# A transformer layer with a routed feed-forward part: the router as one stream, rows gathered by an inverse permutation, the up-projection from rounded products

## The chip, the cores and the metric

One core of a Trainium2 chip. The metric is device time in microseconds: the median of three runs is 1895.24 us (1878.23 to 1910.97).

## What is computed

The input is 2 batches of 2048 tokens of 256 channels. First a local attention is added to it, then the block of which this change touches the second half: a causal attention `y` with its projection, and a mixture of four experts, of which each token goes through one.

```python
x = x + y @ proj_w                       # x: the normalised rows that enter the block
h = layernorm(x, ln2_w, ln2_b)
expert_idx = argmax(h @ router_w)        # 4 experts
for e in range(4):                       # Dff = 1024
    gate, value = split(h @ expert_wv[e], 2)
    out += where(expert_idx == e, (gate * sigmoid(gate) * value) @ expert_proj[e], 0)
return x + out                           # and the sum with the rows ahead of the block
```

## The kernel before

The kernel is five phases, one after the other, with a barrier of all engines between them: local attention, projection for the causal attention, causal attention, router, experts. An engine works off its own list in order; semaphores order the engines among each other. The tokens are 32 tiles (`N`) of 128 rows.

The causal attention (`attend_causal`) matters here for three things. Its SyncE queue loads, in the background, the expert weights `WV` (all four experts, 64 KB a partition) and writes zeros from `ZR` over the buffer `xs_dram` (lines 891, 866). Its scores are made from operands of the type fp32r, called rounded here, of 48 or 49 rows, two products at a time on different rows of the array (lines 1023, 1066). In the trace each such product is one instruction; a product of fp32 operands is two (560 for 280 in line 1487).

The router (`router_phase`) is two passes over the tiles. In the first, TensorE transposes a tile of `yB` (1254) and multiplies it by the projection (1262), two tiles later; ScalarE copies the transposed tile (1196) and makes the normalised residual (1198); VectorE adds the two (1219) and takes statistics (1222). Once all 32 tiles have them, there is one square root and one reciprocal (1188, 1229), and the second pass begins: VectorE normalises (1232) and adds up the residual (1237), TensorE transposes (1254) and multiplies by the four router columns (1268), ScalarE scales and shifts in between (1202).

The expert phase (`expert_phase`) first turns logits into slots: tokens sorted by expert, each expert's share padded to whole tiles, 35 tiles (`NE`) in all. That is a chain of small instructions on VectorE (1403 to 1427) with two products between (1468, 1469). GpSimd then scatters each of the 32 tiles, row by row, into `xs_dram` (1368): 264 KB, the normalised row, the residual row and the token's number. SyncE waits for all 32 scatters and reads tile by tile back, three buffers deep (1360). The loop over the 35 tiles is TensorE's order: `up(j)` (1487, eight products of 512 columns), `rows_in(j + 1)` (transposes of the next tile, 1476), `down(j - 1)` (1509, eight products of 256 columns) and `hidden(j)` (eight transposes, 1499). Beside it ScalarE does the gate's silu (1386) and copies the transposed hidden tile (1390); VectorE multiplies gate and value (1457), copies and scales the next tile's input (1439) and adds the residual (1449); GpSimd scatters the finished rows into the output (1374), once VectorE's sum is there.

The first transposes of the router start at 1341.7 us, the first instructions of the expert phase at 1422.5 us, and the first scatter at 1430.8 us.

## Time and profile before

| what | value |
|---|---|
| median of 3 runs | 1895.24 us |
| profiled execution | 1892.9 us, span 1891.1 us |
| mean granted TensorE clock | 0.92 |
| TensorE busy | 1679.5 us (89%) |
| VectorE, ScalarE, GpSimd busy | 1147.0, 912.9, 141.4 us |
| up to the end of attention, about | 1336 us |
| router | 1336 to 1422 us |
| slots, scatter, read back | 1422 to 1477 us |
| expert tiles | 1477 to 1891 us |

The span is cut into stretches where the phases meet; the last three lines are those that the change touches. Clock is a share of 2.4 GHz: 0.50 is 1.2 GHz. "Busy" counts matmuls whose ends are modelled, so two that overlap are counted once, and a full TensorE can still run at half its clock.

### The profile page before, as it was taken

What the parts mean: (1) busy time and instruction counts of PE and PEld (TensorE: products, weight loads), DVE (VectorE), ACT (ScalarE), POOL (GpSimd) and SP (SyncE); (2) the same over time, 40 slices, a digit from 0 to 9 for tenths busy, and PEclk for the clock granted to TensorE, in tenths of its full rate; (3) what the DMA queues carried; (4) which work ended last, traced back from release to release, by engine and by line L of the source; (5) the groups of instructions that cost most, each with busy time, mean ns of one, the idle gap of its engine ahead of it and who ended that gap; (6) DMA issues with size and microseconds to landing.
All of it is one profiled execution on the core that took longest, in us unless ns stands there. A gap on an engine that the chain in (4) does not pass through costs nothing. (4 is left out here: it accounts for less than half of the span.)

```text
span 1891.1 us, 38699 instructions
## 1 busy us (share of the span) xinstructions
PE 1679.5 (89%) x15459; PEld 995.7 (53%) x15460; DVE 1147.0 (61%) x1735; ACT 912.9 (48%) x1783; POOL 141.4 (7%) x147
## 2 busy tenths in 40 slices
PE   5887778868999999999999999999780799999997
PEld 3554445534555555555555555554680466666664
DVE  4876779967578878787888878781361111122221
ACT  3553424412477777777777777768660111111111
POOL 1002023320000000000000000000005100000000
PEclk9989879965599999999999999999865899999999
DMA  4001013720133322220101102000606111111110
GB/s 138 3 2 46 3 45 124 210 100 26 42 102 97 103 89 96 76 66 5 58 24 45 37 17 64 5 5 10 192 1 240 60 41 32 35 35 34 34 36 20
DMA packets 84978, 113.33 MB, mean 60 GB/s; under 512 B 29089, under 2 KB 47009, under 8 KB 84290
## 3 DMA queue, kind: packets, MB, share of 16 engines
q1 hardware_dynamic: 79282, 96.96, 16.4%
q0 software_dynamic: 4368, 12.92, 1.8%
q8 instruction: 125, 2.05, 0.4%
q10 hardware_dynamic: 1152, 0.99, 0.2%
q14 instruction: 51, 0.42, 0.1%
HBM read 63.02 MB, written 47.87 MB: 59 GB/s over the span
## 5 line engine op out<-in xcount | busy, mean ns | idle before, releaser
L954 DVE TENSOR_REDUCE mxTB<-PS 128x2 f32<-128x1024 f32 (+3 forms) x640 | 665.7, 1064 | 177.1 <-PE PS L1023 91.8
L931 ACT ACTIVATE PRTB<-PS 128x512 f32<-128x512 f32 (+3 forms) x1280 | 610.2, 532 | 256.8 <-PE PS L1076 130.3
L1093 PE MATMUL PS<-PRTB,V 128*17 128x256 f32 (+4 forms) x4864 | 362.7, 371 | 1.5
L1487 PE MATMUL PS<-WV,xTD 128*128 x560 | 248.3, 596 | 0.9 <-DVE xTD L1439 0.9
L1457 DVE TENSOR_TENSOR uD<-sgD,PS 128x1024 f32<-128x1024 f32 x35 | 42.8, 1222 | 258.0 <-PE PS L1487 258.0
L1023 PE MATMUL PS<-stk 48*128 48x512 f32 (+3 forms) x640 | 168.3, 518 | 28.9 <-DVE mxTB L954 19.9
L1487 PEld LDWEIGHTS PS<-WV,xTD 128*128 128x128 f32 x560 | 104.5, 192 | 119.7 <-issue 119.7
L1023 PE MATMUL PS<-stk1TB 48*128 48x512 f32 (+3 forms) x640 | 148.1, 459 | 10.1 <-DVE mxTB L954 10.1
L1390 ACT ACTIVATE uTD<-PS 128x1024 f32<-128x1024 f32 x35 | 35.8, 1024 | 241.2 <-PE PS L1499 241.2
L1093 PEld LDWEIGHTS PS<-PRTB,V 128*17 128x17 f32 x4864 | 82.0, 96 | 125.7 <-issue 82.0
L1066 PE MATMUL PS<-stk 49*128 49x512 f32 (+3 forms) x640 | 146.6, 418 | 1.7 <-ACT PRTB L931 1.0
L1066 PE MATMUL PS<-stk1TB 49*128 49x512 f32 (+3 forms) x640 | 145.3, 405 | 0.7
L1023 PEld LDWEIGHTS PS<-stk 48*128 48x128 f32 x640 | 68.4, 207 | 145.3 <-issue 72.2
L1509 PE MATMUL PS<-WPD,uTD 128*128 x560 | 126.8, 379 | 1.2 <-ACT uTD L1390 1.2
L1023 PEld LDWEIGHTS PS<-stk1TB 48*128 48x128 f32 x640 | 59.6, 183 | 121.0 <-issue 74.1
L1509 PEld LDWEIGHTS PS<-WPD,uTD 128*128 128x128 f32 x560 | 103.7, 190 | 14.6 <-issue 1.9
L1386 ACT ACTIVATE sgD<-PS 128x1024 f32<-128x1024 f32 x35 | 35.8, 1024 | 141.1 <-PE PS L1487 141.1
L333 DVE STREAM_TRANSPOSE prA<-smA 32x1024 f32<-32x1024 f32 x64 | 79.1, 1236 | 18.5 <-PE PS L445 15.0
L1066 PEld LDWEIGHTS PS<-stk1TB 49*128 49x128 f32 x640 | 77.5, 186 | 23.4 <-ACT PRTB L931 12.2
L1076 PE MATMUL PS<-MKTB,HVTB 64*128 64x128 f32 x512 | 87.1, 309 | 0.0
L1066 PEld LDWEIGHTS PS<-stk 49*128 49x128 f32 x640 | 80.0, 200 | 8.8 <-ACT PRTB L931 7.1
L1364 POOL MEMSET XRM<- 128x480 f32 x1 | 0.5, 498 | 1017.7 <-POOLq L1131 1017.7
(156 smaller groups left out, 2035.6 us busy)
## 6 DMA issues: line engine op xcount, KB each, us to landing
ptB_dram<-PBPB SPq DMA_DIRECT2D x8, 2048.0 KB, 7.3
stk<-ptB_dram SPq DMA_DIRECT2D x192, 64.0 KB, 2.3
stk1TB<-ptB_dram SPq DMA_DIRECT2D x192, 64.0 KB, 2.3
xs_dram<-ZRTB SPq DMA_DIRECT2D x35, 264.0 KB, 2.2
xsD<-xs_dram SPq DMA_DIRECT2D x35, 264.0 KB, 2.7
WV<-wv_dram SPq DMA_DIRECT2D x32, 256.0 KB, 3.2
X<-x_dram SPq DMA_DIRECT2D x8, 512.0 KB, 9.1
x1d_dram<-X SPq DMA_DIRECT2D x8, 512.0 KB, 2.9
```

What stands on the lines that cost most here:

```text
L333: last = dve.transpose(pr[b, u, :, :, :, j, :].rearrange("p r i h q -> p r (i h) q"), e[b, :, 4 * CH * u:4 * CH * (u + 1), :])
L931: act.activation(PR[:, n % NP, off:QC], pS[n % 3][:, off:QC], ACT.Exp).then_inc(e_done, 1)
L954: dve.reduce_max(mx[:, q % 2, 2 * p:2 * p + 2, i, k], pM[n % 2][:, :, 0:width(c, i, k)], AX.X).then_inc(m_got, 1)
L1023: last = pe.matmul(out[:, x, 0:w], stk[g % NPAR][r, 0, p, qt * P:(qt + 1) * P], stk[g % NPAR][r, 1, p, k * QC:k * QC + w], start=True, sto ...
L1066: last = pe.matmul(pS[n % 3][:, off:QC], stk[g % NPAR][rows, 1, e // 2, kt * P:(kt + 1) * P], stk[g % NPAR][rows, 0, e // 2, c * QC + off: ...
L1076: pe.matmul(pS[(E * s + e) % 3][:, off:off + P], HV[rows, 1, :], MK[rows, 1, :], start=False, stop=True).then_inc(s_done, 1)
L1093: last = pe.matmul(pO[HD * j:HD * j + VW, cols], V[:, NT * b + kt, HG * hg + j, :], PR[:, (E * s + j) % NP, cols], start=r in BEGIN, stop= ...
L1386: act.activation(sg[:, :], pG[:, 0:F], ACT.Silu).then_inc(silu_done, 1)
L1390: act.activation(uT[:, j % 2, :, :], pU, ACT.Copy).then_inc(ut_ready, 1)
L1457: dve.tensor_tensor(u[:, :], sg[:, :], pG[:, F:2 * F], ALU.mult).then_inc(u_ready, 1)
L1487: last = pe.matmul(pG[:, k * QC:(k + 1) * QC], xT[:, j % 2, c, :], WV[:, bass.ds(e * (CH * 2 * F) + c * 2 * F + k * QC, QC)], start=(c == ...
L1509: last = pe.matmul(pD, uT[:, j % 2, f, :], WP[:, bass.ds(e * (F // P * C) + f * C, C)], start=(f == 0), stop=(f == F // P - 1))
```

## The change

Three parts. **Router.** The two passes become one loop: statistics, square root and reciprocal are taken for four tiles at a time, and a tile's second half (transposes back, scaling, routing) runs nine tiles behind its first half, with buffers of its own in PSUM (two for each direction instead of four in common). The residual sum moves from VectorE to GpSimd. Normalised and residual rows stand side by side in one tile `HR`, and SyncE stores them in token order to a buffer `rows`, four tiles (1 MB) at a time.

**Rows.** Instead of the scatter, the permutation is inverted: for each tile of tokens VectorE writes a one-hot of the place in a slot tile (`PL1`, 128 columns) and three tables of 35 columns (`TL1`: one-hot of the slot tile, times the row, times the token tile), and 32 accumulating products of the two give for each slot the token's number. GpSimd then gathers a slot tile's 128 rows of 2 KB with one indirect DMA, three buffers deep; after the third the gather `j + 3` is issued behind the output's scatter `j`. The zeroing of the buffer, its 35 stores in attention, and the token number in each row go away.

**Up-projection.** Weights and inputs are split in a rounded part and the rounded remainder. Each product of the up-projection becomes three products of rounded operands: remainder times rounded, rounded times remainder, rounded times rounded. The weights are split at the start of the phase, in eight pieces of 2048 columns: ScalarE rounds (8), GpSimd (3) and VectorE (5) subtract. For each tile ScalarE rounds the input (128x256) and VectorE subtracts.

The core of the diff:

```diff
@@ -888,9 +885,7 @@
             sp.dma_start(OT[:, 1, 0:2 * P].rearrange("p (x t) -> p x t", x=2), mask_q).then_inc(consts, 16)
             sp.dma_start(OT[:, 1, 2 * P:4 * P].rearrange("p (x t) -> p x t", x=2), mask_k).then_inc(consts, 16)
...
                 for kind, g, q in beside(s):
...
+        pT = [PS[:, i, 0:C].rearrange("p (c t) -> p c t", c=CH) for i in (0, 1)]
+        pH = [PS[:, i, 0:C].rearrange("p (c t) -> p c t", c=CH) for i in (2, 3)]
...
+            for k in range(NL):
+                t = slice(TC * k, TC * (k + 1))
+                sp.wait_ge(hn_ready, TC * (k + 1))
+                sp.wait_ge(res_ready, TC * (k + 1))
+                sp.dma_start(rows_out[:, t, :], HR[:, t, :]).then_inc(stored, 16)
+            sp.wait_ge(stored, 16 * NL)
+
+        @block.gpsimd
+        def _(pool):
+            for n in range(N):
+                pool.wait_ge(x1_loaded[n // TC], 16)
+                pool.wait_ge(y1_ready, n + 1)
+                pool.tensor_tensor(RES[:, n, :], RES[:, n, :], YY[:, n, :], ALU.add).then_inc(res_ready, 1)
...
+            for n in range(N + BACK):
+                k, i = divmod(n - BACK + 2, TC)
+                if i == 0 and 0 <= k < NL:
+                    act.wait_ge(var_ready, k + 1)
+                    t = slice(TC * k, TC * (k + 1))
+                    act.activation(sd[:, t], ve[:, t], ACT.Sqrt).then_inc(sd_ready, 1)
...
+                    act.activation(yT[:, n % NR, :, :], pT[n % 2], ACT.Copy).then_inc(T_ready, 1)
...
+                m = n - BACK
+                if m >= 0:
+                    act.wait_ge(h_done, m + 1)
+                    if m >= NR:
+                        act.wait_ge(l_done, m - NR + 1)
                     for c in range(CH):
-                        last = act.activation(yT[:, n % NR, c, :], pT[n % NR][:, c, :], ACT.Identity,
+                        last = act.activation(hT[:, m % NR, c, :], pH[m % 2][:, c, :], ACT.Identity,
                                               scale=mem.LNW[:, c:c + 1], bias=mem.LNB[:, c:c + 1])
-                    last.then_inc(T_ready, 1)
+                    last.then_inc(hT_ready, 1)
 
...
+            for s in range(N + TC + 1):
+                if s < N:
+                    dve.wait_ge(p_done, s + 1)
+                    dve.wait_ge(y0_ready, s + 1)
+                    dve.tensor_tensor(YY[:, s, :], pP[s % 2], YY[:, s, :], ALU.add).then_inc(y1_ready, 1)
+                if 0 <= s - 1 < N:
+                    dve.wait_ge(y1_ready, s)
+                    last = dve.bn_stats(st[:, s - 1, :], YY[:, s - 1, :])
+                if 0 < s <= N and s % TC == 0:
+                    t = slice(s - TC, s)
+                    link(last)
+                    for n in range(s - TC, s):
+                        last = dve.bn_aggr(mv[:, n, :], st[:, n, :])
+                    link(last)
+                    dve.tensor_scalar(ve[:, t], mv[:, t, 1], EPS, None, ALU.add).then_inc(var_ready, 1)
+                m = s - TC - 1
+                if m >= 0 and m % TC == 0:
+                    t = slice(m, m + TC)
+                    dve.wait_ge(sd_ready, m // TC + 1)
+                    link(dve.reciprocal(rs[:, t], sd[:, t]))
+                if 0 <= m < N:
+                    dve.tensor_scalar(H2[:, m, :], YY[:, m, :], mv[:, m, 0:1], rs[:, m:m + 1], ALU.subtract, ALU.mult)\
                        .then_inc(hn_ready, 1)
...
+                pe.wait_ge(y_loaded[n // TC], 16)
+                if n >= 2:
+                    pe.wait_ge(T_ready, n - 1)
                 for c in range(CH):
-                    last = pe.transpose(pT[n % NR][:, c, :], src[:, m, c * P:(c + 1) * P], mem.IDF[:, :])
+                    last = pe.transpose(pT[n % 2][:, c, :], YY[:, n, c * P:(c + 1) * P], mem.IDF[:, :])
                 last.then_inc(t_done, 1)
 
...
+            def transposes_back(m):
+                pe.wait_ge(hn_ready, m + 1)
+                if m >= 2:
+                    pe.wait_ge(hT_ready, m - 1)
                 for c in range(CH):
-                    last = pe.matmul(pL[:, E4 * n:E4 * (n + 1)], yT[:, (N + n) % NR, c, :], RW[:, c, :], start=(c == 0), stop=(c == CH - 1))
+                    last = pe.transpose(pH[m % 2][:, c, :], H2[:, m, c * P:(c + 1) * P], mem.IDF[:, :])
+                last.then_inc(h_done, 1)
...
+            def route(m):
...
+            for n in range(N + BACK + LAG):
                 if n < N:
                     transposes(n)
-                if n >= LAG:
+                if 0 <= n - LAG < N:
                     project(n - LAG)
-            for n in range(N + LAG):
-                if n < N:
-                    transposes(N + n)
-                if n >= LAG:
-                    route(n - LAG)
-
-
-def expert_phase(nc, PS, mem, wp, xs_dram, xs_tiles, out):
+                if 0 <= n - BACK < N:
+                    transposes_back(n - BACK)
+                if n - BACK - LAG >= 0:
+                    route(n - BACK - LAG)
+
...
+        LG, WL = mem.LG, mem.WV
+        WL32 = WL[:, :].bitcast(FP32)
+        WH = sb("WH", [P, E4 * CH * 2 * F], FP32R)
+        WH32 = WH[:, :].bitcast(FP32)
...
+
+        PL1 = uT[:, :, :, :].rearrange("p a f t -> p (a f t)").bitcast(BF16).rearrange("p (n t) -> p n t", t=P)
...
+            for i in range(POOL_PARTS):
+                pool.wait_ge(high_ready, i + 1)
+                pool.tensor_tensor(part(WL, i), part(WL32, i), part(WH32, i), ALU.subtract).then_inc(low_pool, 1)
+            pool.wait_ge(src_ready, 1)
+
+            def gather(j):
+                if j >= NX:
+                    pool.wait_ge(x_tr, j - NX + 1)
+                    pool.wait_ge(yo_ready, j - NX + 1)
+                pool.indirect_dma_start(xs[:, j % NX, :], None, rows, bass.IndirectOffsetOnAxis(ap=src[:, j:j + 1], axis=0))\
+                    .then_inc(xs_loaded[j % NX], 16)
+
+            for j in range(NX):
+                gather(j)
             for j in range(NE):
-                pool.wait_ge(dst_ready, j + 1)
                 pool.wait_ge(yo_ready, j + 1)
-
-                pool.indirect_dma_start(out, bass.IndirectOffsetOnAxis(ap=dst[:, j % 2:j % 2 + 1], axis=0),
+                pool.indirect_dma_start(out, bass.IndirectOffsetOnAxis(ap=dst[:, j:j + 1], axis=0),
                                         yo[:, j % 2, :], None, bounds_check=B * T - 1, oob_is_err=False)\
                     .then_inc(o_stored[j % 2], 16)
+                if j + NX < NE:
+                    gather(j + NX)
             for i in range(2):
...
+            for i in range(NPART):
+                act.activation(part(WH, i), part(WL32, i), ACT.Copy).then_inc(high_ready, 1)
+
+            def high(j):
+                act.wait_ge(xt_ready, j + 1)
+                if j >= 2:
+                    act.wait_ge(g_done, j - 1)
+                act.activation(xH[:, j % 2, :, :], xT[:, :, :], ACT.Copy).then_inc(xh_ready, 1)
+
+            high(0)
             for j in range(NE):
                 act.wait_ge(gate_done, j + 1)
                 if j:
                     act.wait_ge(u_ready, j)
                 act.activation(sg[:, :], pG[:, 0:F], ACT.Silu).then_inc(silu_done, 1)
+                if j + 1 < NE:
+                    high(j + 1)
                 act.wait_ge(ut_done, j + 1)
...
+            link(dve.tensor_copy(tilei[:, :], slotf[:, :]))
+            link(dve.tensor_scalar(tilei[:, :], tilei[:, :], 7, None, ALU.logical_shift_right))
+            link(dve.tensor_copy(tilef[:, :], tilei[:, :]))
+            link(dve.scalar_tensor_tensor(out=place[:, :], in0=tilef[:, :], scalar=-float(P), in1=slotf[:, :], op0=ALU.mult, op1=ALU.add))
+            link(dve.tensor_tensor(TL1[:, :, 0, :], mem.IOTA[:, 0:NE].unsqueeze(1).broadcast_to([P, N, NE]),
+                                   tilef[:, :].unsqueeze(2).broadcast_to([P, N, NE]), ALU.is_equal))
+            dve.tensor_scalar(TL1[:, :, 1, :], TL1[:, :, 0, :], mem.ROW[:, 0:1], None, ALU.mult).then_inc(one_hot, 1)
+            dve.tensor_tensor(TL1[:, :, 2, :], TL1[:, :, 0, :], mem.IOTA[:, 0:N].unsqueeze(2).broadcast_to([P, N, NE]), ALU.mult)\
+               .then_inc(one_hot, 1)
+            for k in range(TC):
+                t = slice(N // TC * k, N // TC * (k + 1))
+                dve.tensor_tensor(PL1[:, t, :], mem.IOTA[:, :].unsqueeze(1).broadcast_to([P, N // TC, P]),
+                                  place[:, t].unsqueeze(2).broadcast_to([P, N // TC, P]), ALU.is_equal).then_inc(one_hot, 1)
...
+            dve.wait_ge(inv_done, 1)
+            link(dve.tensor_copy(inv[:, :, :].rearrange("p a j -> p (a j)"), pI))
+            link(dve.scalar_tensor_tensor(out=tokf[:, :], in0=inv[:, 2, :], scalar=float(P), in1=inv[:, 1, :], op0=ALU.mult, op1=ALU.add))
+            dve.tensor_copy(src[:, :], tokf[:, :]).then_inc(src_ready, 1)
+            link(dve.scalar_tensor_tensor(out=dstf[:, :], in0=inv[:, 0, :], scalar=-float(B * T), in1=tokf[:, :], op0=ALU.mult, op1=ALU.add))
+            link(dve.tensor_scalar(dstf[:, :], dstf[:, :], float(B * T), None, ALU.add))
+            link(dve.tensor_copy(dst[:, :], dstf[:, :]))
+            for i in range(POOL_PARTS, NPART):
+                dve.wait_ge(high_ready, i + 1)
+                dve.tensor_tensor(part(WL, i), part(WL32, i), part(WH32, i), ALU.subtract).then_inc(low_ready, 1)
+
...
+                if j:
+                    dve.wait_ge(xh_ready, j)
+                    dve.wait_ge(xl_ready, j)
+                for c in range(CH):
+                    last = dve.tensor_scalar(xT[:, c, :], pX[:, c, :], mem.LNW[:, c:c + 1], mem.LNB[:, c:c + 1], ALU.mult, ALU.add)
+                last.then_inc(xt_ready, 1)
+
+            def low(j):
+                dve.wait_ge(xh_ready, j + 1)
                 if j >= 2:
                     dve.wait_ge(g_done, j - 1)
-                for c in range(CH):
-                    last = dve.tensor_scalar(xT[:, j % 2, c, :], pX[:, c, :], mem.LNW[:, c:c + 1], mem.LNB[:, c:c + 1],
-                                             ALU.mult, ALU.add)
-                last.then_inc(xt_ready, 1)
+                dve.tensor_tensor(xL[:, j % 2, :, :], xT[:, :, :], xH[:, j % 2, :, :].bitcast(FP32), ALU.subtract).then_inc(xl_ready, 1)
...
-                dve.tensor_tensor(dst[:, j % 2:j % 2 + 1], xs[:, j % NX, 2 * C:2 * C + 1], mem.SLOT[:, j:j + 1], ALU.add).then_inc(dst_ready, 1)
                 dve.tensor_tensor(yo[:, j % 2, :], pD, xs[:, j % NX, C:2 * C], ALU.add).then_inc(yo_ready, 1)
 
             xT_out(0)
+            low(0)
...
+                    low(j + 1)
...
+            for n in range(N):
+                if n % (N // TC) == 0:
+                    pe.wait_ge(one_hot, 3 + n // (N // TC))
+                last = pe.matmul(pI, PL1[:, n, :], TL1[:, n, :, :].rearrange("p a j -> p (a j)"), start=n == 0, stop=n == N - 1)
+            last.then_inc(inv_done, 1)
...
-                pe.wait_ge(xt_ready, j + 1)
+                pe.wait_ge(xl_ready, j + 1)
+                if j == 0:
+                    pe.wait_ge(high_ready, NPART)
+                    pe.wait_ge(low_pool, POOL_PARTS)
+                    pe.wait_ge(low_ready, NPART - POOL_PARTS)
...
-                        last = pe.matmul(pG[:, k * QC:(k + 1) * QC], xT[:, j % 2, c, :],
-                                         WV[:, bass.ds(e * (CH * 2 * F) + c * 2 * F + k * QC, QC)],
-                                         start=(c == 0), stop=(c == CH - 1))
+                        at = bass.ds(e * (CH * 2 * F) + c * 2 * F + k * QC, QC)
+                        o = pG[:, k * QC:(k + 1) * QC]
+                        pe.matmul(o, xL[:, j % 2, c, :], WH[:, at], start=c == 0, stop=False)
+                        pe.matmul(o, xH[:, j % 2, c, :], WL[:, at], start=False, stop=False)
+                        last = pe.matmul(o, xH[:, j % 2, c, :], WH[:, at], start=False, stop=c == CH - 1)
```

## Rows read from the trace of the kernel before

**Rows 1.** Busy time by stretch: us, engines, TensorE's clock, DMA share, GB/s

```profile
1341.60:1379.50 37.90, 36.63 (x192) 30.92 (x192) 24.06 (x64) 28.73 (x65) 0.00 (x0) 0.96 0.62 203
...
1383.00:1421.60 38.60, 38.25 (x192) 37.63 (x192) 21.04 (x64) 25.64 (x64) 0.00 (x0) 0.50 0.01 1
...
1430.00:1475.50 45.50, 0.00 (x0) 0.02 (x1) 0.49 (x3) 0.00 (x0) 30.80 (x32) 0.50 0.61 239
...
1490.00:1880.00 390.00, 388.80 (x1434) 241.62 (x1433) 79.52 (x168) 69.63 (x68) 33.43 (x34) 1.00 0.11 34
```

**Rows 2.** Chain of waits in the expert tiles: start us, us, what

```profile
1477.08 9.17 PE PS L1487 x16
...
1500.19 6.87 PE PS L1487 x16
...
1507.28 3.46 PE PS L1509 x16
...
1511.61 6.87 PE PS L1487 x16
```

**Rows 3.** TensorE in order of time, router: start us, us, instruction

```profile
1346.58 1.03 PE L1262 MATMUL PS<-PWC,yTC 128*128 128x256 f32 x4
...
1347.66 1.03 PE L1262 MATMUL PS<-PWC,yTC 128*128 128x256 f32 x4
...
1401.52 0.85 PE L1268 MATMUL PS<-RWC,yTC 128*128 128x4 f32 x4
...
1402.23 0.67 PE L1254 MATMUL PS<-IDFN,XRM 128*128 128x128 f32 x2
...
1402.69 0.85 PE L1268 MATMUL PS<-RWC,yTC 128*128 128x4 f32 x4
```

**Rows 4.** VectorE in order of time, from logits to slots

```profile
1427.58 0.17 DVE L1419 TENSOR_SCALAR baseD<-tsD 128x4 f32<-128x4 f32 x1
...
1429.73 0.18 DVE L1427 CAST slotD<-slotfD 128x32 uint32<-128x32 f32 x1
```

**Rows 5.** Groups by line and shape: count, busy us, mean ns, idle before

```profile
L322 DVE TENSOR_TENSOR smA<-PS,mxA 128x2048 f32<-128x2048 f32 x8 | 18.3, 2292 | 0.3
...
L252 ACT ACTIVATE smA<-smA 128x2048 f32<-128x2048 f32 x8 | 15.3, 1911 | 6.0 <-DVE smA L322 6.0
...
L554 POOL TENSOR_TENSOR qkPB<-raPB,rbPB 128x512 f32<-128x512 f32 x32 | 40.7, 1272 | 89.7 <-DVE raPB L643 89.7
```

**Rows 6.** Rounded products in attention, and two groups of weight loads

```profile
910.23 0.50 PE L1023 MATMUL PS<-stk 48*128 48x512 f32 x2
...
910.56 0.40 PE L1066 MATMUL PS<-stk 49*128 49x512 f32 x2
...
910.80 0.20 PE L1073 MATMUL PS<-MKTB,HVTB 64*128 64x64 f32 x2
...
L1509 PEld LDWEIGHTS PS<-WPD,uTD 128*128 128x128 f32 x560 | 103.7, 190 | 14.6 <-issue 1.9
...
L1066 PEld LDWEIGHTS PS<-stk 49*128 49x128 f32 x640 | 80.0, 200 | 8.8 <-ACT PRTB L931 7.1
```

**Rows 7.** An expert tile in order of time: down-projection, sum, scatter

```profile
1518.54 3.62 PE L1509 MATMUL PS<-WPD,uTD 128*128 x16
...
1522.27 0.42 DVE L1449 TENSOR_TENSOR yoD<-PS,xsD 128x256 f32<-128x256 f32 x1
...
1523.54 0.98 POOL L1374 DMA_INDIRECT out_dram<-yoD,dstD  x1 [10.41 <-DVE yoD L1449]
```

**Rows 8.** Reads of the expert tiles, line 1360

```profile
DMA to landing us min/median/max: 2.5/2.7/4.2
```

**Rows 9.** Scatters of the rows, line 1368

```profile
DMA to landing us min/median/max: 2.7/2.7/4.5
```

**Rows 10.** A stretch with transposes alone: stretch, and TensorE's one group

```profile
249.00:259.00 10.00, 7.94 (x52) 5.21 (x50) 8.40 (x27) 0.00 (x0) 8.88 (x14) 1.00 0.40 133
...
L460 PE MATMUL PS<-IDFN,yTA 128*128 128x128 f32 x51 | 8.1, 280 | 1.7 <-DVE yoA L343 1.7
```

163 lines of the change are left out of this document (63 added, 100 removed).

## The prediction, made before the change was run

> **What bounds the kernel now.** I read the stretches first, then the chain of waits, then the order of time inside each stretch. The change touches only what follows the causal attention, so everything up to 1341 us is left as it is; the 35 clearing stores that go from attention's SyncE queue stand in no wait of the chain there, and I count them at nothing (should one have delayed a store of maxima, that would be a small gain). Three stretches are left.
>
> In the router the first pass over 32 tiles has TensorE full at clock 0.96, the second has it full at clock 0.50 [rows 1]. Tiles follow each other by 1347.66 - 1346.58 = 1.08 us in the first and by 1402.69 - 1401.52 = 1.17 us in the second [rows 3]. Then TensorE stands idle from 1430 to 1475.5 [rows 1]: 32 scatters, GpSimd busy for 30.8 us [rows 1], the landing of the last [rows 9], and a read back [rows 8]. From 1477.1 on the expert tiles come every 1511.61 - 1500.19 = 11.42 us, of which the up-projection takes 6.87 (16 passes of 0.429) and the down-projection 3.46 (16 passes of 0.216) [rows 2]; TensorE is busy for 388.8 of 390 us at clock 1.00 [rows 1], so a shorter up-projection counts in full until something else ends last.
>
> **Router as one stream.** Of the first pass a tile's 1.08 us are four projection passes (0.86) and two transposes (0.22). The second pass adds two transposes and four routing passes; those took 0.46 + 0.71 us at half clock [rows 3]. At full clock I halve the transposes (0.22, as in the first pass). For the routing passes the half-clock spacing of 0.71 / 4 and the step of 0.21 between them lie close to what a weight load costs; I take 0.43 for the four, half of their 0.85. A tile of both passes is then 1.08 + 0.65 = 1.73 us. ScalarE was busy for 28.7 and 25.6 us in the two passes [rows 1], 1.70 a tile, so it is right behind. VectorE had 24.1 and 21.0, 1.4 a tile, of which one of four pieces, the residual sum, goes to GpSimd (at most 0.8 for 256 columns, by the 1.27 of 512 [rows 5]). None is above TensorE. Edges: 3.7 us for the first tile as today plus 8 tiles of 1.08 [rows 3] before the first transpose back, 12.4; 23 tiles of 1.73, 39.8; nine tiles of the second kind alone, at half clock as today, 9 x 1.17 = 10.5; 1.2 for the copy of the logits and the change of phase. Sum 63.9, against 1422.5 - 1341.7 = 80.8: **17 us less**. The store of the last megabyte of rows stands ahead of the end of the phase: its inputs are ready some 8 us before the last logits, and a read of a quarter of its size lands in 2.7 [rows 8], so I count it as covered (at most 2 us if not). Ends: 21.5 less if the tail keeps full clock; 20 more if the stream falls to half clock (rival B).
>
> **From logits to the first expert tile.** The phase begins at 1422.5; slots are ready at 1429.9 [rows 4], 7.4 us later; with the same instructions up to the slot sums, 6.9. Added on VectorE before the gather can start: four small ones of 0.2 each (spacing of the small ones [rows 4]), 0.85; three one-hots of 1120 columns and four of 1024. The nearest row is 2.29 us for 2048 columns [rows 5], so 1.3 and 1.2: 3.9 + 4.9. The last eight products after them and their latency, 1.3; three copies, 0.7. Source rows are known 18.6 us after the start. GpSimd starts a gather 0.9 later as it starts a scatter today, and it lands in 2.7 to 4.5 us [rows 9]: by 24. Meanwhile the weights are split: ScalarE rounds eight pieces of 2048 columns at 1.91 [rows 5], 15.3 us, all in shadow; GpSimd subtracts three (four times the 1.27 of 512 columns, less its fixed part: 4.6 each, done by 16, before it is wanted for the gather); VectorE subtracts five at 2.2 only after the indices, so 18.6 + 0.6 (destinations) + 11.0 = 30.2. This, not the gather, ends last. Then the first tile: two copies 0.75, rounding 0.4, remainder 0.45, hand-overs 0.15. First product at 32.0, today at 1477.1 - 1422.5 = 54.6: **22.6 us less**; bounds 27 (one-hots in 16 bits at half the price) and 17 (GpSimd and VectorE slowing each other by a third). The first tile's up-projection ran cold for four microseconds, 9.17 us [rows 2]; 24 short products in the same state need some 7.2: **2 less**.
>
> **The up-projection.** It is 24 rounded products of 512 columns instead of 8 full ones of two passes each. The row for a rounded product of this width is in attention, two at a time on separate rows of the array: from 910.56 to the next product at 910.80, 0.24 us, and from 910.23 to 910.56, 0.33 [rows 6]. The weight loads, 0.19 us and as long for rounded as for full products [rows 6], vanish behind the products in the down-projection, whose passes of 256 columns in two steps are 0.216 apart and as long in the array as a rounded one of 512. I take 0.216, since nothing stands between these products that does not stand between those: 24 x 0.216 = 5.18, 1.69 less than 6.87. Ends: 0.216 and 0.323 (load uncovered, the 0.33 of rows 6). A tile becomes 9.73.
>
> Is anything else as long as 9.73? Inputs for the next tile (product of gates 1.22, two copies 0.75, rounding 0.4, remainder 0.45, hand-overs) are ready about 3.2 us after the last up-product, and TensorE has 4.55 us of other work there. The gather is nearer. It now stands behind the output's scatter on GpSimd, which waits for VectorE's sum: from the start of the down-projection to the sum 1522.27 - 1518.54 = 3.73 (less 0.08 for the dropped index sum), to the scatter 1.27 [rows 7], to the gather once more 1.27 (the pace of today's scatters), landing L, transposes 0.27, and the down-projection follows. A round is 6.46 + L. With 2.7 [rows 8, 9] it is 9.16, hidden by 0.57; from L = 3.27 it is the bound. The worst landings of today's loads and scatters (4.2, 4.5) come in few of 35; I add 3 us. So 34 x 1.69 = **57.5 less, 3 more**.
>
> Sum: 17 + 22.6 + 2 + 57.5 - 3 = 96 us off the profiled execution's 1892.9 (span 1891.1), 1797; the median shown is 2.3 above that execution, so **1798 us**.
>
> **Rivals.**
> A. Weight loads not covered. For: of attention's rounded products one pair is 0.33 ahead of the next [rows 6]. Against: those follow products of another shape, and one gap of 0.24 shows cover. 24 x 0.107 more, 2.57 a tile, 35 times: +90, less the 3 for late gathers: 1885. The Trainium skill, "TensorE: Matmul & The Clock Gate", Part 3 on packing small matmuls, says that a weight load overlaps a running matmul only if it goes to other row groups; by that rule the time would be this rival's. The down-projection's passes, on all rows and 0.216 apart with a load each, disagree with it.
> B. The router's stream at half clock. Today the second pass never leaves 0.50 although TensorE is always busy [rows 1]; a mixed tile, half of it transposes and narrow products, could stay there after its first stall. It would take 2 x 1.08 + 1.17 = 3.33, so 23 x 1.6 = +36: 1834. Against: a stretch of ten microseconds with nothing but transposes, TensorE busy 7.9, kept 1.00 after it had risen [rows 10]. The same page of the Trainium skill, Part 4 on PE-mode transposes, says that they do not hold the clock up; rows 10 disagree.
> C. The gather lands in 4.2 us, as the slowest of today's loads [rows 8]: 10.66 a tile, 34 x 0.93 - 3 = +29: 1826. A read that GpSimd addresses row by row has no row here.
> D. The other side: a rounded product on the whole array takes two steps a column, 0.43 us, so that the change does not do what it says. 24 x 0.43 = 10.3, +5.1 in 35 tiles, +180: 1977, slower. It decides from 0.33 a product on (96 / 840 above 0.216), where all other gains are eaten. Against: in rows 6 no pair of 512 columns takes more than 0.33. For: those use 48 rows and not 128.
>
> **Numbers.** Forecast 0.60, B 0.15, C 0.11, A 0.09, D 0.05. The forecast's own range is 1783 to 1815; with B and C in it, 1778 to 1845, which leaves A and D out (0.14). Two per cent, about what a measurement of this kernel can tell, is 38 us: faster 0.86, within it 0.09 (A), slower 0.05 (D).
>
> **What would show it.** Up-products 0.216 apart (A: 0.32, D: 0.43); tiles 9.7 us apart with no idle time ahead of the rows' transposes (C: idle there, ended by a DMA); clock 0.9 or more over the router's middle, and 60 to 65 us from first transpose to the change of phase; first up-product 32 us after the expert phase begins, the last wait there ended by VectorE's subtractions. Wrong I would be most of all if VectorE and GpSimd hinder each other in the split of weights, or if a round trip of the router's stream (sum, statistics, root, normalise) is longer than the nine tiles given to it.

## The result and the profile after

The changed kernel took 1808.68 us (median of four runs, 1804.35 to 1816.28) beside 1888.18 us for the kernel before (1878.23 to 1910.97): a ratio of 0.9602 with a 95% interval of 0.9545 to 0.9658. That is 79.5 us less; 1798 us had been forecast, with a range of 1778 to 1845. The profiled execution took 1806.85 us, its span 1804.9. So the direction and the range held. Taken apart, though, two terms of the sum of 96 us were too large, and 10.9 us of what the two profiled executions differ by are not shown to be an effect of the change. These are their marks. The 57.5 us of the up-projection are 34 tiles behind the first, 33 of them in the fourth line (with the first tile's 2 us, less the 3 for late gathers) and one in the fifth:

| part | before | after | less | forecast |
|---|---|---|---|---|
| start to the router's first transposes | 1341.7 | 1330.8 | 10.9 | 0 |
| router, to the first instruction of the expert phase | 80.85 | 62.41 | 18.4 | 17 |
| from there to the first up-product | 54.53 | 41.92 | 12.6 | 22.6 |
| first up-product to that of the 35th tile | 388.28 | 345.19 | 43.1 | 54.8 |
| from there to the end | 25.71 | 24.56 | 1.2 | 1.7 |

**The router and the phases behind it**, the changed kernel's busy time by stretch (length, then busy us and instructions of TensorE, its weight loads, VectorE, ScalarE and GpSimd, then TensorE's granted clock, DMA share and GB/s). These lines answer to [rows 1].

```profile
1345.00:1375.00 30.00, 30.00 (x213) 27.27 (x212) 26.85 (x86) 27.78 (x78) 13.32 (x19) 1.00 0.68 235
...
1387.00:1393.00 6.00, 5.10 (x29) 4.99 (x28) 0.58 (x2) 3.09 (x9) 0.00 (x0) 0.57 0.88 328
1393.00:1435.00 42.00, 5.40 (x38) 3.86 (x38) 38.55 (x47) 15.35 (x10) 18.59 (x6) 0.50 0.32 119
1445.00:1785.00 340.00, 339.21 (x1672) 286.75 (x1671) 89.92 (x166) 83.70 (x102) 64.88 (x65) 0.99 0.13 38
```

In the middle of the router TensorE is busy for all of 30 us at clock 1.00, with both kinds of work in the mixture; before, the second kind stood alone at 0.50 [rows 1]. The stretch from 1393 to 1435 is the one to look at: TensorE works for 5.4 us of 42, VectorE for 38.55. From 1445 on TensorE is full again.

**VectorE in that stretch**, the changed kernel in order of time (start, us, line, instruction), and GpSimd's own line:

```profile
1396.29 0.29 DVE L1467 COPY totD<-PS 128x128 f32<-128x128 f32 x1 [1.37 <-PE PS L1556]
1396.62 3.40 DVE L1468 TENSOR_TENSOR_SCAN inc_D<-RESETM,totD 128x128 f32<-128x128 f32 x1
1400.05 4.31 DVE L1470 TENSOR_SCALAR nfD<-inc_D 128x4 f32<-128x4 f32 x1
1404.39 4.44 DVE L1471 CAST niD<-nfD 128x4 int32<-128x4 f32 x1
1408.87 0.17 DVE L1472 TENSOR_SCALAR niD<-niD 128x4 int32<-128x4 int32 x1
...
1395.21 13.60 POOL L1403 TENSOR_TENSOR WV<-WV,WHD 128x2048 fp32r<-128x2048 f32 x3 [10.89 <-ACT WHD L1428]
```

A conversion of four columns lasts 4.44 us, and its next neighbour of the same kind 0.17. GpSimd subtracts three parts of the weights in 13.60 us, from 1395.21 on: its three instructions end at about 1399.7, 1404.3 and 1408.8, and those are the moments at which VectorE's three long instructions end. They take 12.15 us together, and 0.76 where GpSimd stands idle (shown below): 11.4 us more on the path to the first gather.

**An up-projection in the loop**, the changed kernel's TensorE in order of time, and the gathers of line 1410 (issue to landing). They answer to [rows 2] and [rows 8]:

```profile
1520.15 0.39 PE L1586 MATMUL PS<-WV,xHD 128*128 x1
1520.38 0.39 PE L1587 MATMUL PS<-WHD,xHD 128*128 x1
1520.61 0.39 PE L1585 MATMUL PS<-WHD,xLD 128*128 x1
1520.84 0.39 PE L1586 MATMUL PS<-WV,xHD 128*128 x1
...
DMA to landing us min/median/max: 3.2/3.3/4.4
```

The rounded products start 0.23 us apart (each is 0.39 long and overlaps the next), not 0.216; 24 of them make the tile 10.06 us long, where 9.73 was forecast. A gather lands in 3.3 us, not 2.7.

### The profile page after: what moved, and what is told of

Same layout as the page of the kernel before. It is cut to its first block and busy times, and to the rows that moved or that the text cites. A ratio compares the mean times of both kernels' runs of the same rounds, so it can differ in the third digit from the quotient of the medians.

```text
span 1804.9 us, 39698 instructions
## 1 busy us (share of the span) xinstructions
PE 1611.2 (89%) x15771; PEld 1029.9 (57%) x15772; DVE 1188.2 (66%) x1737; ACT 938.5 (52%) x1833; POOL 183.9 (10%) x183
## 5 line engine op out<-in xcount | busy, mean ns | idle before, releaser
L1087 PE MATMUL PS<-PRTB,V 128*17 128x256 f32 (+4 forms) x4864 | 358.4, 367 | 1.4
L1017 PE MATMUL PS<-stk 48*128 48x512 f32 (+3 forms) x640 | 161.5, 497 | 29.4 <-DVE mxTB L948 20.5
L1017 PE MATMUL PS<-stk1TB 48*128 48x512 f32 (+3 forms) x640 | 148.9, 462 | 10.1 <-DVE mxTB L948 10.1
L1060 PE MATMUL PS<-stk 49*128 49x512 f32 (+3 forms) x640 | 142.6, 404 | 1.7 <-ACT PRTB L925 1.1
L1585 PE MATMUL PS<-WHD,xLD 128*128 x280 | 114.6, 409 | 9.4 <-DVE xLD L1528 9.4
L1191 POOL TENSOR_TENSOR HRC<-HRC,YYC 128x256 f32<-128x256 f32 x32 | 23.2, 725 | 954.3 <-DVE YYC L1236 954.3
L1587 PE MATMUL PS<-WHD,xHD 128*128 x280 | 110.8, 396 | 0.0
L1586 PE MATMUL PS<-WV,xHD 128*128 x280 | 110.4, 394 | 0.0
L1434 ACT ACTIVATE xHD<-xTD 128x256 fp32r<-128x256 f32 x35 | 14.6, 417 | 152.1 <-DVE xTD L1521 152.1
```

Source lines behind the costliest of these rows:

```text
L1017: last = pe.matmul(out[:, x, 0:w], stk[g % NPAR][r, 0, p, qt * P:(qt + 1) * P], stk[g % NPAR][r, 1, p, k * QC:k * QC + w], start=True, sto ...
L1060: last = pe.matmul(pS[n % 3][:, off:QC], stk[g % NPAR][rows, 1, e // 2, kt * P:(kt + 1) * P], stk[g % NPAR][rows, 0, e // 2, c * QC + off: ...
L1087: last = pe.matmul(pO[HD * j:HD * j + VW, cols], V[:, NT * b + kt, HG * hg + j, :], PR[:, (E * s + j) % NP, cols], start=r in BEGIN, stop= ...
L1585: pe.matmul(o, xL[:, j % 2, c, :], WH[:, at], start=c == 0, stop=False)
L1586: pe.matmul(o, xH[:, j % 2, c, :], WL[:, at], start=False, stop=False)
L1587: last = pe.matmul(o, xH[:, j % 2, c, :], WH[:, at], start=False, stop=c == CH - 1)
```

## The experiments

Twelve kernels were run, one of them the changed kernel once more. Since the time up to the router differs between executions by far more than what was asked for (below), two lengths inside the profile are given beside the medians: the *lead*, from the first instruction of the expert phase to the first up-product, and the *rest*, from that first instruction to the end. For the changed kernel they are 41.92 and 411.66 us, for the kernel before 54.53 and 468.5.

### VectorE splits all weights

```diff
-        POOL_PARTS = 3
+        POOL_PARTS = 0
...
-                    pe.wait_ge(low_pool, POOL_PARTS)
```

> Changed kernel with GpSimd's three weight subtractions given to VectorE, which does all eight behind the indices. Theory: in the changed kernel three small VectorE instructions (lines 1468, 1470, 1471: 3.40, 4.31, 4.44 us) waited for GpSimd's three subtractions of 4.56 us; without them they take 0.42, 0.17, 0.17 again, slots and the gather come 11.4 us earlier, the three subtractions moved to VectorE cost 6.9, and the first product comes about 37.4 us after the phase's first VectorE instruction instead of 41.9: some 4.5 us faster. Rival: they waited for something else (the 4 MB load of the down-projection's weights, which runs at that time, or ScalarE's roundings): the three stay as long, and the kernel is 6.9 us slower.

Measured: 1809.97 us, ratio 0.9603 (0.9575 to 0.9631); lead 37.16, rest 410.5. VectorE in order of time in this variant, the same three instructions, and its eight subtractions:

```profile
1404.04 0.42 DVE L1468 TENSOR_TENSOR_SCAN inc_D<-RESETM,totD 128x128 f32<-128x128 f32 x1
1404.49 0.17 DVE L1470 TENSOR_SCALAR nfD<-inc_D 128x4 f32<-128x4 f32 x1
1404.70 0.17 DVE L1471 CAST niD<-nfD 128x4 int32<-128x4 f32 x1
...
1418.42 17.70 DVE L1513 TENSOR_TENSOR WV<-WV,WHD 128x2048 fp32r<-128x2048 f32 x8
```

With GpSimd's subtractions gone the three are short again, while ScalarE's roundings and the loads of `WP` still run beside them: it was GpSimd. The lead falls by 4.8 us, since VectorE now has three more subtractions (6.6 us) to do. The rest falls by 1.2 only, and the median is that of the changed kernel. In this execution the third tile took 14.08 us: its gather was 2.13 us late for TensorE, and the down-projection behind that pause ran for 5.21 us instead of 3.6.

### GpSimd splits behind its gathers

```diff
-        POOL_PARTS = 3
+        POOL_PARTS = 2
...
             for j in range(NX):
                 gather(j)
+            for i in range(POOL_PARTS):
+                pool.tensor_tensor(part(WL, i), part(WL32, i), part(WH32, i), ALU.subtract).then_inc(low_pool, 1)
```

The loop that stood ahead of the gathers goes.

> Changed kernel with GpSimd's share of the weight subtractions moved behind the first three gathers and cut from three pieces to two (VectorE does six). Theory: the slot chain runs free, source rows are known 17.5 us after the phase's first VectorE instruction, GpSimd is through at about 31, VectorE at 31.3, first product at about 33 instead of 41.9: 9 us faster, if the two engines do not hinder each other while both subtract. Rival: they do hinder each other also there (VectorE's 2.29 us pieces next to GpSimd's grow by up to 4.5 each): first product at 38 to 42, at most 4 us faster.

Measured: 1816.4 us, ratio 0.9655 (0.9602 to 0.9708); lead 41.35, rest 411.1. Groups by line between 1402 and 1444 in this variant (count, busy us, mean ns, idle before):

```profile
L1513 DVE TENSOR_TENSOR WV<-WV,WHD 128x2048 fp32r<-128x2048 f32 x6 | 21.9, 3718 | 0.0
...
L1414 POOL TENSOR_TENSOR WV<-WV,WHD 128x2048 fp32r<-128x2048 f32 x2 | 12.2, 6130 | 0.0
```

Both engines lose when both subtract: GpSimd takes 6.1 us a part instead of 4.6, and VectorE's six parts take 8.2 us more than six times 2.29. All of it falls on the two that met a part of GpSimd: they took 6.6 us each, the other four 2.29. Done one after the other, the eight parts would take 6 x 2.29 + 2 x 4.56 = 22.9 us, and VectorE was at it for 21.90. So the two engines worked in turns, and sharing this work between them is a loss: VectorE alone did all eight parts in 17.70 us in the variant before. The lead of 41.35 us is the rival's outcome.

### GpSimd subtracts in small pieces

```diff
-                pool.tensor_tensor(part(WL, i), part(WL32, i), part(WH32, i), ALU.subtract).then_inc(low_pool, 1)
+                for q in range(8):
+                    s = slice(i * PART + q * PART // 8, i * PART + (q + 1) * PART // 8)
+                    last = pool.tensor_tensor(WL[:, s], WL32[:, s], WH32[:, s], ALU.subtract)
+                last.then_inc(low_pool, 1)
```

> The changed kernel with each of GpSimd's three subtractions of 2048 columns issued as eight of 256 columns. Theory A (a small VectorE instruction that meets a GpSimd subtraction waits until that one instruction is over): the three stalls of 3.40, 4.31 and 4.44 us shrink to at most 0.7 us each, GpSimd's work takes 1 to 2 us longer in all but may meet more of VectorE's instructions, and the first product comes 33 to 37 us behind the start of the routing work instead of 41.9. Theory B (VectorE waits for as long as GpSimd has subtractions in its queue): the stalls are as long in sum, 11 to 12 us, and the first product stays at 41 to 43 us.

Measured: 1804.47 us, ratio 0.9556 (0.9480 to 0.9633); lead 40.18, rest 408.4. In order of time in this variant:

```profile
1398.33 0.51 DVE L1473 TENSOR_SCALAR nfD<-inc_D 128x4 f32<-128x4 f32 x1
1398.87 0.65 DVE L1474 CAST niD<-nfD 128x4 int32<-128x4 f32 x1
...
1403.78 0.29 DVE L1482 TENSOR_TENSOR inc_D<-inc_D,PS 128x128 f32<-128x128 f32 x1
...
1412.31 6.75 DVE L1499 TENSOR_TENSOR uTD<-IOTAM,placeD 128x1024 bf16<-128x1024 f32 x4
...
1395.91 22.07 POOL L1405 TENSOR_TENSOR WV<-WV,WHD 128x256 fp32r<-128x256 f32 x24 [10.90 <-ACT WHD L1431]
```

Theory A holds for the single instruction: it waits for one GpSimd instruction, now of 0.73 us at the median, and no longer; the small ones take 0.5 to 0.66 us. Its forecast of the lead (33 to 37) does not hold. The pieces let more of VectorE's instructions in between and hinder nearly each of them (not the sum at 1403.78, of whose two inputs one is in PSUM); GpSimd is at it for 22.07 us instead of 13.60, so that even the four one-hots, 4.62 us alone, take 6.75. What was three long stalls is now a score of short ones, and 1.7 us is all that is left of the 11.4.

### Weights split by need

```diff
+            split(range(FIRST_PARTS))                # 2: the parts of one expert; all on VectorE
...
             xT_out(0)
             low(0)
+            split(range(FIRST_PARTS, NPART))
...
-                    pe.wait_ge(low_pool, POOL_PARTS)
-                    pe.wait_ge(low_ready, NPART - POOL_PARTS)
+                    pe.wait_ge(low_ready, e * CH + CH)
+                if j == 1:
+                    pe.wait_ge(low_ready, NPART)
```

> The changed kernel, but VectorE does all eight subtractions of the weights' split: two (one expert) ahead of the first tile, six behind the first tile's own operands; the first tile's products wait only for the parts of their own expert. GpSimd subtracts nothing. Theory (the path from the logits to the first product carries the stalled small instructions, 11.4 us, and the parts of experts not needed yet): first product 24 us behind the start of the routing work instead of 41.9; the first tile's product with the gate waits for the six parts (13.3 us), which gives back 4 us; the net is 14 us, some 0.8%. Rival: the clock at the first tiles' start and the six parts give it all back, since TensorE's cold start only moves; then the time is that of the changed kernel within 0.2%.

Measured: 1804.74 us, ratio 0.9601 (0.9511 to 0.9691), with the changed kernel at 1809.71 in the same group; lead 24.07, rest 401.6. In order of time in this variant:

```profile
1415.00 4.49 DVE L1512 TENSOR_TENSOR WV<-WV,WHD 128x2048 fp32r<-128x2048 f32 x2
...
1420.96 13.29 DVE L1512 TENSOR_TENSOR WV<-WV,WHD 128x2048 fp32r<-128x2048 f32 x6
1421.32 0.79 PE L1588 MATMUL PS<-WHD,xLD 128*128 x1 [2.39 <-DVE xLD L1529]
...
1434.17 1.21 DVE L1545 TENSOR_TENSOR uD<-sgD,PS 128x1024 f32<-128x1024 f32 x1
1435.44 1.97 PE L1600 MATMUL PS<-IDFN,uD 128*128 128x128 f32 x8 [5.33 <-DVE uD L1545]
```

The first product comes where it was forecast, and the six remaining parts then hold up the gates' product until 1434.17. TensorE idles for 5.33 us and starts the second tile at half clock again: 8 us are given back where 4 were expected. The rest is 10.1 us shorter than the changed kernel's, the largest gain among the variants that keep three products. The whole runs (1800.80 to 1826.07) do not tell it from the changed kernel.

### Kept warm

```diff
+            def warm(n):
+                for _ in range(n):
+                    pe.matmul(pD, WH[:, 0:P], WH[:, 0:C], start=True, stop=True)
...
+            warm(20)     # ahead of the inversion; 14 behind it, 8 behind the rows' transposes, 28 ahead of hidden(0)
```

> The variant that splits the weights by need, with products of 256 columns that nobody reads put into TensorE's idle stretches ahead of the first tile's products (42 of them) and ahead of the first tile's transposes of the hidden values (28). Theory (14 of the first tile's products and 16 of the second's ran at half clock only because TensorE had idled before them): the granted clock is 1.00 from the first product on, products 0.23 us apart; the first tile's products end 3 us earlier, which VectorE's six subtractions hide, the second tile's start is 3 us cheaper, so from the start of the routing work to the end of the program 401.6 becomes 397 to 399 us. Rival: the added products hold up the inversion's products or the rows' transposes, and the 401.6 stays or grows.

Measured: 1800.85 us (four runs, 1787.91 to 1820.59), ratio 0.9570 (0.9476 to 0.9663); lead 24.07, rest 401.8. Busy time by stretch in this variant, two products of the first tile, and the third tile's rows and down-projection:

```profile
1400.00:1405.00 5.00, 3.73 (x21) 3.44 (x19) 4.47 (x10) 0.00 (x0) 3.04 (x2) 0.50 0.18 52
1405.00:1410.00 5.00, 4.14 (x14) 3.59 (x15) 4.52 (x5) 1.70 (x2) 1.95 (x2) 0.50 0.36 105
...
1410.10 0.63 PE L1595 MATMUL PS<-WV,xHD 128*128 x1
1410.52 0.63 PE L1596 MATMUL PS<-WHD,xHD 128*128 x1
...
1442.45 0.69 PE L1576 MATMUL PS<-IDFN,xsD 128*128 128x128 f32 x2 [2.03 <-DMA xsD<-hr_dram,srcD]
1442.94 5.02 PE L1616 MATMUL PS<-WPD,uTD 128*128 x16
```

The theory falls for the first tile: with the added products in front of it the clock was still 0.50, and products came 0.42 us apart until 1411.7. The second tile's start did become cheaper (half clock for 1.3 us instead of 4): it took 10.65 us, 11.92 without the fillers. But the third tile lost more than that, 13.91 us after 12.12. It waited 2.03 us for its gather (1.83 without the fillers), and the down-projection behind that pause took 5.02 us instead of 3.65. Whether the fillers shape that, or only this execution, is not shown. The 401.6 stays: the rival's outcome, by another way than the rival's, since the lead is the same to the hundredth and nothing was held up ahead of the first tile.

### Full products again

```diff
-                        pe.matmul(o, xL[:, j % 2, c, :], WH[:, at], start=c == 0, stop=False)
-                        pe.matmul(o, xH[:, j % 2, c, :], WL[:, at], start=False, stop=False)
-                        last = pe.matmul(o, xH[:, j % 2, c, :], WH[:, at], start=False, stop=c == CH - 1)
+                        last = pe.matmul(o, xT[:, j % 2, c, :], WL32[:, at], start=c == 0, stop=c == CH - 1)
```

The split of the weights and of the inputs goes with it.

> Changed kernel with the third part undone: up-projection again from eight full fp32 products, no weights split, no inputs split. Theory (the tile's period is set by TensorE alone): 11.42 us a tile instead of 10.06, +46 over 34 tiles; the first product no longer waits for the split and comes about 23 us after the phase's first VectorE instruction instead of 41.9, -19; sum +27 us. This is then all that the third part is worth, against the 59.5 that the prediction gave it before the split's price. Rival: part of the 10.06 is the gather's round trip, which would stay under 11.42 and cost nothing there; the sum is the same, but the idle time ahead of the rows' transposes (6.5 us in the changed kernel) goes.

Measured: 1843.55 us (four runs, 1826.73 to 1867.22), ratio 0.9789 (0.9746 to 0.9832); tiles 11.42 apart, lead 22.64, rest 438.0. The rounding by itself is worth 438.0 - 411.7 = 26.3 us, against 27 expected: the tiles gain 44.4 and the last one 1.3, and the preparation of the weights takes 19.3 of it back on the way to the first product. The other two parts of the change, the stream and the gather, make up the rest of the gain: without the rounding the lead is 31.9 us shorter than before, the router 18.9.

### A fixed offset into the weights

```diff
+                        fix = slice(c * 2 * F + k * QC, c * 2 * F + (k + 1) * QC)
-                        pe.matmul(o, xL[:, j % 2, c, :], WH[:, at], start=c == 0, stop=False)
+                        pe.matmul(o, xL[:, j % 2, c, :], WH[:, fix], start=c == 0, stop=False)
```

The third product likewise; both then read the first expert's weights whatever the tile's expert is.

> Changed kernel in which the two products with the rounded weights take a fixed place in them (that of the first expert) instead of one from a register; the product with the remainders keeps the register. So the output is that of partly wrong weights. In the changed kernel the products are 0.2285 us apart on average (0.232, 0.225, 0.228), 0.216 was predicted. Rival: the 0.0125 more comes from address arithmetic, one or two register instructions of 46 ns for three products; then two of three products come 0.216 apart and the tile takes about 9.85. Theory: it is the price of a rounded product of 512 columns itself, as in attention (0.24 from pair to pair): spacings unchanged, tile 10.05.

Measured in one run: 1809.58 us, period 10.06, rest 409.7. In order of time in this variant:

```profile
1520.69 0.39 PE L1587 MATMUL PS<-WV,xHD 128*128 x1
1520.91 0.39 PE L1588 MATMUL PS<-WHD,xHD 128*128 128x512 f32 x1
1521.14 0.39 PE L1586 MATMUL PS<-WHD,xLD 128*128 128x512 f32 x1
1521.38 0.39 PE L1587 MATMUL PS<-WV,xHD 128*128 x1
```

The spacing is the same, so the 0.23 us is not the price of an address computed from a register. What makes it longer than the 0.216 of a full product's pass no run here shows.

### Two products, with three buffers and with four

```diff
-                        pe.matmul(o, xL[:, j % 2, c, :], WH[:, at], start=c == 0, stop=False)
-                        pe.matmul(o, xH[:, j % 2, c, :], WL[:, at], start=False, stop=False)
+                        pe.matmul(o, xH[:, j % 2, c, :], WL[:, at], start=c == 0, stop=False)
```

> The changed kernel without the product of the activations' low part and the weights' high part: two rounded products a chunk instead of three, the result is less exact. Asked is what bounds the tile loop next. If TensorE still does: period 10.06 - 8 x 0.2285 = 8.23 us, and 62 us less over 34 tiles. Rival, the prediction's round of the gather (6.46 us and the landing of 3.3 us, three buffers): the period stays at 9.7 to 9.8, and the transposes of the rows wait for the gather in nearly every tile.

Measured in one run: 1847.32 us, period 9.93, rest 403.2. (The time as a whole is long because of what happened in attention in this execution; it is told at the end.) The second variant adds

```diff
-        NX = 3
+        NX = 4
```

> The two-product variant (the product of the activations' low part is left out) with four buffers for gathered rows instead of three. Its tiles took 9.93 us where TensorE's own work would be 8.23, and TensorE waited 1.37 us a tile for the gather's landing. Theory (the round from the sum that frees a buffer through the scatter, the gather and its landing is what bounds it): a gather then has a tile more to land, the wait goes, and the period is 8.2 to 8.5 us, from the start of the routing work to the end 345 to 355 us instead of 403.2. Rival (GpSimd's or the DMA queue's own throughput bounds it, or another chain of inputs): the period stays above 9 us.

Measured in one run: 1748.19 us, period 8.28, rest 346.9. The rows' transposes (line 1568) in the variant with three buffers: in order of time, then what the idle time before them was ended by (us, times; weight loads and products are counted together, the products alone waited 51.5 us, 33 times); and then the same for four buffers, where only the first gather of the phase was waited for:

```profile
1525.24 0.40 PE L1586 MATMUL PS<-WHD,xHD 128*128 x1
1527.01 0.44 PE L1568 MATMUL PS<-IDFN,xsD 128*128 128x128 f32 x2 [1.37 <-DMA xsD<-hr_dram,srcD]
...
  DMA xsD<-hr_dram,srcD: 112.6, 65
```

```profile
  issue: 4.7, 1
  DMA xsD<-hr_dram,srcD: 4.5, 1
```

With three buffers the round of the gather is what bounds a shorter tile, and it is 9.93 us: 3.68 from the down-projection to the sum, 1.26 to the scatter, 1.32 to the gather, 3.4 for the landing, 0.27 for the transposes. A fourth buffer takes it away altogether, and TensorE's own work of 8.28 us is left. In the changed kernel the same round is hidden, by some 0.13 us (10.06 less 9.93, an estimate from two executions).

### The router in two passes

```diff
-        LAG, BACK = 2, 9
+        LAG, BACK, ROOT = 2, N + 2, 9
```

The transposes back and the logits of a tile then stand behind all 32 projections; the order on VectorE and the roots of four tiles at a time stay.

> The changed kernel with the normalised tiles' transposes and the logits put behind all 32 projections (32 tiles of the first kind, then 32 of the second), all else alike. Theory (the stream gains because the short transposes and logit products stand among products that keep the clock up): the first pass runs 36.5 us as in the kernel before, the second has 32 x 1.173 us at half clock as there, but without the 5 us gap between the passes; router 75 to 77 us instead of 62.4, the time 13 us longer than the changed kernel's. Rival (what is gained is only the gap between the passes and the clock is not a matter of the mixture): the second pass runs at the full clock, 0.62 us a tile, and the router takes 57 to 62 us, the time equal or a little shorter.

Measured: 1839.4 us, ratio 0.9739 (0.9651 to 0.9828); from the first transposes to the expert phase 85.98 us. Busy time by stretch in this variant (columns as in the first view above):

```profile
1375.00:1390.00 15.00, 13.54 (x62) 9.32 (x60) 14.72 (x50) 7.77 (x23) 7.55 (x11) 1.00 0.47 178
...
1410.00:1430.00 20.00, 20.00 (x104) 20.00 (x103) 0.00 (x0) 13.36 (x34) 0.00 (x0) 0.50 0.00 1
```

And VectorE's normalisation in this variant, from 1355 to 1385 us (count, busy us, mean ns):

```profile
L1253 DVE TENSOR_SCALAR HRC<-YYC,mvC,rsC 128x256 f32<-128x256 f32 x21 | 13.1, 625 | 0.2
```

In all it missed its 75 to 77 us by some 10, and the median is 29.7 us above the changed kernel's in the same group where 13 were expected (22.4 of them in the router). The second pass is as forecast: TensorE always busy, at half clock, a tile every 1.17 us as in [rows 3]. The first pass was not: its tiles come every 1.41 us, because VectorE now carries the sum, the statistics and the normalisation of each tile in it and is busy for 14.72 of 15 us. So the theory on the clock stands, and the stream does a second thing that the prediction did not name: it spreads VectorE's work over the time that TensorE needs anyway. Part of VectorE's load is again GpSimd's doing. A normalisation takes 0.41 us in the kernel before, where GpSimd stands idle; here most of them meet GpSimd's residual sum (0.73 us), end when it ends, and take 0.57 to 0.77, 0.625 at the mean. The same holds for the changed kernel (0.622 at the mean), where TensorE hides it. So moving the sum to GpSimd, which took 0.43 us of VectorE's time away, gave about half of it back.

### The clearing stores put back, beside the changed kernel itself

```diff
             later = list(early)
+            later += [(cleared[:, i, :], ZR[:, :]) for i in range(NE)]
```

> The changed kernel with the 35 stores of zeros put back where they were in attention, onto a tensor that nobody reads, with their memset. Theory (counted at nothing in the prediction): they cost nothing, and the 11 us by which attention ended earlier in the changed kernel's profile are the execution's own scatter; the time is within 0.4% of the changed kernel beside it, and the router's first transposes lie in 1325 to 1342. Rival: the stores delay attention's loads; then all of 8 to 11 us come back, 1817 to 1820, and the start of the router lies at 1338 or later.

> The changed kernel itself, as the reference of this group of runs. Two things are asked. Up to the router's first transposes its code is the one of the two variants beside it: that mark lay at 1325.0 to 1337.0 us in five profiled executions of kernels without the clearing stores. If it is a matter of the execution, it falls anywhere in that band again. The span behind it, to the first product of the up-projection and through the tiles, should repeat to within 1 us: router 62.4, then 41.9, period 10.06.

Measured: 1810.93 us with the stores, 1809.71 for the changed kernel; ratios 0.9579 (0.9497 to 0.9661) and 0.9601 (0.9513 to 0.9689). The router's first transposes start at 1340.6 and at 1335.25 us. Over the executions without the stores that mark lies anywhere from 1322.0 to 1345.6 (and once at 1379.8). So the 10.9 us of the first line of the table are not shown to be the stores' doing; with a scatter this wide, a few microseconds of them cannot be ruled out either. Ten of the twelve executions without the stores have the mark ahead of both executions with them (1340.6 and 1341.7), which speaks for a few. With the stores the mark lies in the rival's stretch (1338 or later) and within the scatter too; the time, 1.2 us above its neighbour, is not the rival's 1817. The lead and the rest repeat: 41.93 and 411.6 for the changed kernel, 41.91 and 411.15 with the stores. The control's router took 63.6 us from its first transposes, 1.2 more than expected.

## Why the prediction was right, and where it was not

**What held.** The router: 18.4 us less against 17; full clock in the middle, half at the tail, a tile every 1.70 us in the middle against 1.73. The stream's rival at half clock (B) falls. The gather's round, 6.46 us and the landing, holds to 0.1 us: the variant of two products shows 9.93 where the sum gives 6.46 + 3.4 = 9.86. Of the lead, the parts that GpSimd does not touch were sized well one by one: VectorE's five subtractions took 11.10 us (11.0 in the sum), a GpSimd part 4.56 (4.6), and the last wait was ended by VectorE's subtractions as stated. Rivals C and D fall with the landing of 3.3 us and the spacing of 0.23.

**The step that failed: VectorE's work beside GpSimd was priced as if GpSimd stood idle.** The sum put the slots' chain and the one-hots at the durations that [rows 4] and [rows 5] show, where GpSimd stood idle, named the collision only as the end of its range at 17 us less, and told of it again as what would make the prediction wrong. It came out worse than that end, 12.6 us less, and in a form the end did not picture: not a third on everything, but three small instructions waiting for three large ones, 11.4 us. The lead would have been 30.5 us without them, against 32.0. The router has the same error, hidden behind TensorE: the prediction put VectorE at 1.4 us a tile less the sum that moves to GpSimd, and it was busy for 26.85 of 30 us, 1.52 a tile. The Trainium skill, "SBUF — State Buffer", section "Who interferes with whom", says that VectorE and GpSimd share a pair of SBUF ports as an exclusive lock held for a whole instruction, taken by single-source copies and scalar operations in their two-port modes; that operations with two SBUF inputs contend with GpSimd's reads too; and that a VectorE instruction with at most one SBUF input, outside those modes, does not contend. The traces here agree: the scan, the scalar operation and the conversion stall to the end of one GpSimd instruction, the copy from PSUM at 1396.29 does not, nor does the sum with one input in PSUM in the run with small pieces (0.29 us beside GpSimd), and pieces of an eighth make stalls of about 0.5 us.

**The term that was mis-sized: the rounded product.** 24 x 0.216 should have been 24 x 0.2285, so a tile is 10.06 and not 9.73, 34 x 0.33 = 11.2 us. The 0.216 was taken from passes of full products of 256 columns, the lower end of the bounds; the 0.24 of [rows 6], the only row of a rounded product of this width, was nearer, and would have given 10.3; what was measured lies between the two. Rival A is not what happened: the weight loads are covered. The Trainium skill, "TensorE: Matmul & The Clock Gate", Part 3, says that a weight load overlaps running products only where the row groups differ; each of the 24 loads here goes to all 128 rows, lasts 0.19 us, and the products are still 0.23 apart, so by the measurement they do overlap.

**The term that came only in part: the first tile's 2 us.** The first tile's products did take 7.4 us (7.2 in the sum), but from its first product to the second tile's only 0.9 us were saved (10.55 after 11.47): TensorE waited 1.17 us for the gates' product and 0.54 for the remainder. It then ran eight products of the second tile at half clock, 11.69 us instead of 10.06. This last part is not the same in every execution. In the run with the fixed offset TensorE waited the same 1.17 us there, kept its clock, and the two tiles took 10.12 and 10.07; in the changed kernel's second execution they took 10.72 and 11.70.

**The term that was too dear: late gathers.** 3 us were put aside. The weight loads ahead of five of the rows' transposes waited 2.0 us in sum, and the 32 tiles behind the second took 1.2 us more than 32 x 10.056. The longer landing (3.3 us for 2.7) was hidden by the longer tile; with a tile of 9.73 it would have been the bound, by the prediction's own 3.27.

**Where luck helped.** The 10.9 us at the start of the router stand in no term. Without them the two profiled executions differ by 75.3 us, 20.7 less than the 96 of the sum. The stall (11.4), the spacing (11.2) and the start of the first two tiles (2.7) are 25.3; the router (1.4), the rest of the lead (1.4) and the late gathers (1.8) give 4.6 back. The medians differ by 79.5, and the forecast of 1798 us lies no further than 10.7 from the median of 1808.68 also because it was made against 1895.24 and not against the 1888.18 of all four runs. So the time came out nearer to the forecast than the gain did.

## What to carry to other kernels

When work moves to GpSimd "into the shadow", look at what VectorE has on the path at that moment, however small: an instruction of 0.17 us cost 4.44 because it met one of 4.56, and one of 0.41 in the router cost up to 0.77. Sort preparation by who needs it first, as the split by need did (a lead of 24.07 us instead of 41.92), and then ask what the postponed part holds up. And before shortening a loop's main engine, write down the next round as a sum with its buffers: here it stood some 0.13 us behind, invisible in a profile in which TensorE is busy for 339.2 of 340 us.

## What the runs showed of the hardware

**TensorE can lose its clock while it is busy.** Attention's code is the same in all the variants, but for the clearing stores; between its first and its last product 912 to 935 us went by in all the profiled executions but one, in which it was 966. Stretches of that execution (the variant of two products with three buffers), and the same stretch of the changed kernel:

```profile
1200.00:1320.00 120.00, 119.28 (x1079) 61.83 (x1071) 77.66 (x87) 67.64 (x146) 0.00 (x0) 0.73 0.02 5
```

```profile
1200.00:1320.00 120.00, 118.01 (x1267) 60.46 (x1259) 57.13 (x70) 88.76 (x191) 0.00 (x0) 0.96 0.03 7
```

TensorE was busy for 119.28 of 120 us and got a mean clock of 0.73, where another execution got 0.96. Nothing in the code up to there tells the two apart, and why it happened stays open. It is also why a difference of 5 us between two variants could be read only from the marks behind attention.

**Filler products did not bring the full clock in time.** With 42 products that nobody reads in three groups ahead of the first tile, the granted clock was still 0.50 when its products began and for 3.5 us more. It had been so for 5.9 us without the fillers (split by need), and for 3.8 us in the changed kernel, which has none. So the earlier rise is not shown to be their doing.

**A late gather can lower the clock.** In the tile loop the pauses of 2.13 us (VectorE splits all weights) and 2.03 us (kept warm) were followed by down-projections of 5.21 and 5.02 us at a mean clock of 0.68 and 0.71; a pause of 1.83 us (split by need) was followed by one of 3.65 us at 1.00. Three pauses in three executions are no rule.
